# Local attention in 64-slot score tiles for all heads, in a pipeline of six transformer layers

**Profiler page.** One profiled execution on the slowest core, in us unless ns is written; L12 is line 12 of the kernel. 1 busy time (PEld: TensorE's weight loads), 2 busy tenths in 40 slices (PEclk: granted clock), 3 DMA queues, 4 the chain that ended last, 5 costly groups with the idle time before them and its releaser, 6 DMA issues. The chain is left out here.

```text
span 961.5 us, 37605 instructions; the slowest of 8 cores (954.2 to 961.5 us)
## 1 busy us (share of the span) xinstructions
PE 831.4 (86%) x14714; PEld 673.5 (70%) x14714; DVE 837.0 (87%) x3314; ACT 665.1 (69%) x2474; POOL 477.7 (50%) x480
## 2 busy tenths in 40 slices
PE   6668999989989998998999877888888888888686
PEld 2346778878878887887888755766776777776553
DVE  7567998999898899989989438999999999999675
ACT  2136999999998998998999834555554555555333
POOL 1199989989988998998998310000000000000112
PEclk9667999999999999999999975555555555555599
DMA  5102022020311202121020010000000000000000
GB/s 151 51 14 77 13 75 70 22 65 13 89 40 38 78 14 64 24 78 60 12 79 13 13 30 4 4 5 4 4 5 4 4 5 4 4 5 4 1 1 11
DMA packets 16560, 30.11 MB, mean 31 GB/s; under 512 B 4200, under 2 KB 7296, under 8 KB 16384
## 3 DMA queue, kind: packets, MB, share of 16 engines
q1 hardware_dynamic: 16384, 27.71, 10.7%
HBM read 21.15 MB, written 0.26 MB: 22 GB/s over the span
## 5 line engine op out<-in xcount | busy, mean ns | idle before, releaser
L1790 DVE TENSOR_SCALAR sb_rec_scaled_w<-sb_keep_lru_w,sb_rec_state 128x128 f32<-128x128 f32 x1024 | 246.0, 280 | 1.5
L838 ACT ACTIVATE sb_lay_prob<-ps_lay_bankS,sb_lay_nmax,sb_lay_rn 128x128 f32<-128x128 f32 x384 | 170.8, 470 | 7.9 <-DVE sb_lay_nmax L1139 6.8
L968 POOL TENSOR_TENSOR sb_lay_rn<-sb_lay_floor,sb_keep_power 128x8 f32<-128x8 f32 x96 | 160.0, 1667 | 4.2
L581 PE MATMUL ps_lay_bankA<-sb_keep_wqkv,sb_lay_xs 128*128 128x512 f32 x432 | 145.1, 449 | 19.6 <-DVE sb_lay_xs L1074 10.0
L1836 DVE TENSOR_TENSOR_SCAN sb_rec_state<-sb_rec_factor,sb_rec_state 128x2 f32<-128x2 f32 x1024 | 143.2, 159 | 9.8 <-ACT sb_rec_factor L1696 5.1
L976 POOL TENSOR_TENSOR sb_lay_rot<-sb_lay_rot,sb_lay_rotb 128x512 f32<-128x512 f32 x96 | 124.6, 1309 | 0.4 <-DVE sb_lay_rotb L1096 0.4
L581 PEld LDWEIGHTS ps_lay_bankA<-sb_keep_wqkv,sb_lay_xs 128*128 128x128 f32 x432 | 75.6, 202 | 39.0 <-DVE sb_lay_rotb L1096 18.3
L1483 PE MATMUL ps_keep_a0even<-sb_rec_factor,sb_rec_scaled_w 128*32 128x1 f32 x2040 | 72.9, 202 | 27.5 <-ACT sb_rec_factor L1696 7.3
L1483 PE MATMUL ps_keep_a0odd<-sb_rec_factor,sb_rec_scaled_w 128*32 128x1 f32 x2048 | 73.3, 202 | 23.7 <-DVE sb_rec_scaled_w L1790 4.1
L1696 ACT ACTIVATE sb_rec_factor<-ps_keep_a0even 128x1 f32<-128x1 f32 x256 | 43.8, 171 | 67.8 <-PE ps_keep_a0even L1483 64.2
L1483 PEld LDWEIGHTS ps_keep_a0even<-sb_rec_factor,sb_rec_scaled_w 128*32 128x32 f32 x2040 | 51.2, 140 | 51.2 <-DVE sb_rec_scaled_w L1790 34.8
(11 more groups left out here) (353 smaller groups left out, 2179.7 us busy)
## 6 DMA issues: line engine op xcount, KB each, us to landing
sb_keep_wraw<-att_wqkv SPq DMA_DIRECT2D x36, 256.0 KB, 5.3
sb_keep_vmix<-sb_keep_vtok SPq DMA_DIRECT2D x48, 128.0 KB, 2.3
sb_lay_wo<-att_wo SPq DMA_DIRECT2D x6, 512.0 KB, 4.5
sb_lay_w<-ffn_w SPq DMA_DIRECT2D x6, 384.0 KB, 4.9
sb_keep_wraw<-moe_w SPq DMA_DIRECT2D x6, 256.0 KB, 4.6
sb_lay_w<-ffn_w SPq DMA_DIRECT2D x6, 192.0 KB, 4.8
sb_keep_scale<-att_scale SPq DMA_DIRECT2D x6, 128.0 KB, 5.3
sb_keep_lru_w<-lru_w SPq DMA_DIRECT2D x1, 576.0 KB, 8.8
```

What stands on the lines that cost most here:

```text
L581: last = pe.matmul(bank[:, :], xs[a][:, i % 2, :], wqkv[c][:, j, :], start=(n == 0), stop=(n == 2))
L838: last = act.activation(prob[:, place, :], bankS[:, q % 2, k * P:(k + 1) * P], ACT.Exp, bias=nmax[:, place:place + 1], scale=rn[:, i % 2, ...
L968: pool.tensor_tensor(rn[:, i % 2, j, :], floor[:, i % 2, j, :], keep["power"][:, 0:1].broadcast_to([P, HB]), ALU.pow).then_inc(rn_done, 1)
L1790: dve.tensor_scalar(scaled_w[n][:, t % 2, :], w[:, W_HF[n], :], v[n][:, t:t + 1], None, ALU.mult).then_inc(kept_scaled[n], 1)
```

**Old kernel.**

| | before |
|---|---|
| median of 3 runs | 962.62 us |
| profiled execution | 963.55 us |
| its span, slowest core | 961.5 us (cores 954.2 to 961.5) |
| TensorE busy | 831.4 us (86%), weight loads 673.5 us |
| VectorE, ScalarE, GpSimd busy | 837.0, 665.1, 477.7 us |
| exponentials (L838) | 384 of 470 ns, and 384 reads of the sum of 217 ns |
| powers on GpSimd (L968) | 96 of 1,667 ns |
| transfers into `vmix` | 48 of 128 KB, 2.3 us each |

**Reference program.**

```python
DIM, DEPTH, HEADS, DIM_HEAD, WINDOW = 128, 6, 16, 64, 32

def local_attention(q, k, v):                 # b, h, n, d
    nw = n // w
    bq, bk, bv = (t.reshape(b, h, nw, w, d) for t in (q, k, v))
    def look(t):                              # the window before, and its own
        p = jnp.pad(t, ((0, 0), (0, 0), (1, 0), (0, 0), (0, 0)))
        return jnp.concatenate([p[:, :, :nw], p[:, :, 1:]], axis=3)
    bk2, bv2 = look(bk), look(bv)
    mask = (it < jb) | (it > jb + w) | (jb == -1)
    sim = jnp.where(mask, -big, jnp.einsum('bhwie,bhwje->bhwij', bq, bk2) * 8.0)
    return jnp.einsum('bhwij,bhwje->bhwie', jax.nn.softmax(sim, -1), bv2)

for i in range(DEPTH):
    x = attn_layer(shift_tokens(x), Wqkv[i], q_scale[i], k_scale[i], Wo[i]) + x   # l2norm and rotary on q, k
    x = ffn_layer(shift_tokens(x), ln_g[i], ln_b[i], W1[i], b1[i], W2[i], b2[i]) + x   # layer norm, gelu gate
```

**Change tried.** The scores of all 16 heads are formed at once, for each window of 32 queries against the 64 slots that it may see, so the tile of weights is 128 queries by 16 heads by 64 slots. The weights of a pair of heads are transposed together. V is held with the even heads apart from the odd ones, and three window copies (`vwin`) are filled by eight transfers an item, so that each value product has 64 slots of one window. The mask is that of a 32 by 64 window. VectorE takes one maximum over all heads and normalises heads 0 to 7 in one operation; GpSimd normalises heads 8 to 15 in another. The lists of all engines are rewritten; on ScalarE the three Gelus follow each other, VectorE's rotations are split into a cosine and a sine part, and there is one more step in which the pipeline drains.

```diff
-    LAST_LAG = 8
+    LAST_LAG = 9
...
-        kT = f.sb("kT", [P, NPAIR, 2, P])
+        kT = f.sb("kT", [P, NPAIR, 2 * P])
...
-        prob = f.sb("prob", [P, HEADS, P])
+        prob = f.sb("prob", [P, HEADS, SLOTS])
...
-        pT = f.sb("pT", [P, HEADS, P])
+        pT = f.sb("pT", [P, NPAIR, P])
...
-        GROUPS = [("u", 0, 5), ("t", 0, 2), ("t", 1, 2), ("t", 2, 2),
-                  ("p", 0, 3), ("p", 1, 3), ("t", 3, 2), ("p", 2, 3),
-                  ("p", 3, 3)]
+        GROUPS = [("p", 1, 4), ("u", 0, 5), ("t", 1, 2), ("t", 0, 2),
+                  ("p", 0, 3), ("t", 2, 2), ("t", 3, 2)]
...
-                sp.dma_start(vmix[0:WIN, i % 2, :], vtok[0:WIN, u, :]).then_inc(vmix_in[i % 2], 16)
-                sp.dma_start(vmix[LAST:P, i % 2, :], vtok[LAST:P, (u - 1) % UNITS, :]).then_inc(vmix_in[i % 2], 16)
+                win, filled = vwin[:, i % 2, :, :], vwin_in[i % 2]
+                sp.dma_start(win[0:DH, 0, :], vtok[DH:P, u, 0, :]).then_inc(filled, 16)
+                sp.dma_start(win[DH:P, 0, :], vtok[0:DH, u, 1, :]).then_inc(filled, 16)
+                for par in range(2):
+                    rows = par * DH
+                    sp.dma_start(win[rows:rows + DH, 1, :], vtok[WIN:LAST, u, par, :]).then_inc(filled, 16)
+                    sp.dma_start(win[rows:rows + WIN, 2, :], vtok[LAST:P, (u - 1) % UNITS, par, :]).then_inc(filled, 16)
+                    sp.dma_start(win[rows + WIN:rows + DH, 2, :], vtok[0:WIN, u, par, :]).then_inc(filled, 16)
...
+            def turn_p(s, half, lag):
+                i = item(s, lag)
+                if i is None:
+                    return
+
+                pe.wait_ge(normed[half], i + 1)
+                pairs = prob[:, :, :].rearrange("p (k b) n -> p k (b n)", b=2)
+                turn(i, "p", half, lambda k: pairs[:, half * HQ + k, :])
+
+            def scores(s, lag):
                 i = item(s, lag)
                 if i is None:
                     return
                 u = i % UNITS
 
+                pe.wait_ge(t_out, max(copies("t", j, i) for j in range(NQK)) + 1)
+                need(pe, exp_done, i * NQ)
                 if i == 0:
                     pe.wait_ge(keep["const_in"], 48)
                 rows = [slice(par * DH, (par + 1) * DH) for par in range(2)]
+                own = (i % 2) * P
                 for par in range(2):
                     pe.matmul(bankS[:, par, :], keep["pattern"][rows[par], :], keep["mask"][rows[par], min(u, 1), :], start=True, stop=False,
                               skip_group_check=True)
+                for k in range(NPAIR):
+                    for w in range(WPB):
+                        queries = slice(w * WIN, (w + 1) * WIN)
+                        if w:
+                            seen = [(0, SLOTS, own + (w - 1) * WIN)]
+                        elif u and own:
+                            seen = [(0, SLOTS, own - WIN)]
+                        elif u:
+                            seen = [(0, WIN, 2 * P - WIN), (WIN, WIN, own)]
+                        else:
+                            seen = [(WIN, WIN, own)]
+                        for to, n, at in seen:
+                            for par in range(2):
+                                last = pe.matmul(bankS[queries, par, k * SLOTS + to:k * SLOTS + to + n], qT[rows[par], k, queries],
+                                                 kT[rows[par], k, at:at + n], start=False, stop=k == NPAIR - 1, skip_group_check=True)
+                last.then_inc(s_ps, 1)
+
+            def values(s, half, lag):
+                i = item(s, lag)
+                if i is None:
+                    return
+                u = i % UNITS
+
+                pe.wait_ge(t_out, copies("p", half, i) + 1)
+                pe.wait_ge(vwin_in[i % 2], 128 * (i // 2 + 1))
+                need(pe, o_out, 2 * i + half)
+                win = vwin[:, i % 2, :, :]
+                seen = [(win[0:DH, 2, :], win[DH:P, 2, :]), (vtok[0:DH, u, 0, :], win[DH:P, 0, :]),
+                        (win[0:DH, 1, :], win[DH:P, 1, :]), (win[0:DH, 0, :], vtok[DH:P, u, 1, :])]
                 for k in range(HQ):
+                    pair = half * HQ + k
+                    for w in range(WPB):
                         for par in range(2):
+                            rows = slice(par * DH, (par + 1) * DH)
+                            last = pe.matmul(bankO[rows, k * P + w * WIN:k * P + (w + 1) * WIN], seen[w][par][:, pair * DH:(pair + 1) * DH],
+                                             pT[rows, pair, w * WIN:(w + 1) * WIN], start=True, stop=True, skip_group_check=True)
                 last.then_inc(av_ps, 1)
...
             for s in steps():
                 project_qk(s, 3, 2)
-                scores(s, 1, 3)
+                spread(s, 5)
+                u = entering(s, 6)
+                if u is not None:
+                    entry.pe_variance(pe, 2 * u)
+                scores(s, 3)
+                turn_p(s, 1, 4)
                 gates(s, 5)
                 ups(s, 5)
                 u = entering(s, 6)
                 if u is not None:
-                    entry.pe_variance(pe, 2 * u + 1)
+                    entry.pe_spread(pe, 2 * u)
                 values(s, 1, 4)
+                turn_qk(s, 1, 2)
                 project_v(s, 0, 2)
-                turn_qk(s, 0, 2)
                 ffn_output(s, 5)
                 u = entering(s, 6)
                 if u is not None:
-                    entry.pe_spread(pe, 2 * u + 1)
-                turn_qk(s, 1, 2)
+                    entry.pe_variance(pe, 2 * u + 1)
                 project_v(s, 1, 2)
                 output(s, 4)
-                turn_qk(s, 2, 2)
-                turn_p(s, 0, 3)
+                u = entering(s, 6)
+                if u is not None:
+                    entry.pe_spread(pe, 2 * u + 1)
                 project_qk(s, 0, 1)
+                turn_qk(s, 0, 2)
+                mean(s, 4)
+                project_qk(s, 1, 1)
                 u = entering(s, 6)
                 if u is not None:
                     entry.pe_candidate(pe, u)
-                mean(s, 4)
-                project_qk(s, 1, 1)
+                turn_p(s, 0, 3)
+                turn_qk(s, 2, 2)
+                project_qk(s, 2, 1)
+                turn_qk(s, 3, 2)
+                variance(s, 4)
                 u = entering(s, 5)
                 if u is not None:
                     pe.wait_ge(v_out, NV * ITEMS)
                     entry.pe_deviation(pe, u)
-                scores(s, 0, 2)
-                turn_p(s, 1, 3)
-                turn_qk(s, 3, 2)
-                variance(s, 4)
-                project_qk(s, 2, 1)
-                u = entering(s, 5)
-                if u is not None:
-                    entry.pe_variance(pe, 2 * u)
-                turn_p(s, 2, 3)
                 values(s, 0, 3)
-                spread(s, 4)
-                turn_p(s, 3, 3)
-                u = entering(s, 5)
-                if u is not None:
-                    entry.pe_spread(pe, 2 * u)
...
-                    place = q * HQ + k
-                    last = act.activation(prob[:, place, :], bankS[:, q % 2, k * P:(k + 1) * P], ACT.Exp, bias=nmax[:, place:place + 1],
-                                          scale=rn[:, i % 2, q // 2, 2 * k + q % 2:2 * k + q % 2 + 1], accum_out=psum[:, place:place + 1])
+                    act.wait_ge(t_ps, copies("p", q // 2, i - 1) + 1)
+                for k in range(q * HP, (q + 1) * HP):
+                    for par in range(2):
+                        hd, place = 2 * k + par, par * NPAIR + k
+                        last = act.activation(prob[:, hd, :], bankS[:, par, k * SLOTS:(k + 1) * SLOTS], ACT.Exp, bias=nmax[:, place:place + 1],
+                                              scale=rn[:, i % 2, hd // HB, hd % HB:hd % HB + 1], accum_out=psum[:, hd:hd + 1])
                 last.then_inc(exp_done, 1)
...
-                copy_p(s, 3, 4)
-                gelu(s, 0, 5)
-                square(s, 3, 2)
-                gelu(s, 1, 5)
-                gelu(s, 2, 5)
+                copy_o(s, 1, 4)
+                exponentials(s, 0, 3)
+                exponentials(s, 1, 3)
                 next_weights(s, (2, 3), 2)
-                copy_o(s, 1, 4)
-                exponentials(s, 2, 3)
+                copy_qk(s, 1, 2)
+                square(s, 0, 1)
                 copy_qk(s, 0, 2)
-                copy_qk(s, 1, 2)
-                exponentials(s, 3, 3)
                 u = entering(s, 7)
                 if u is not None:
                     entry.act_tanh_tanh(act, u)
+                exponentials(s, 2, 3)
                 u = entering(s, 6)
                 if u is not None:
                     entry.act_tanh(act, u)
-                copy_qk(s, 2, 2)
-                square(s, 0, 1)
-                next_weights(s, (4, 5), 2)
                 copy_p(s, 0, 3)
+                centred_square(s, 4)
+                square(s, 1, 1)
+                exponentials(s, 3, 3)
```

(129 more changed lines are left out.)

129 lines of the change are left out of this document (33 added, 96 removed).

**Outcome.** The edit cost 1.5% of the run time.

The changed kernel takes 977.45 us, median of 4 runs (973.55 to 982.83), against 962.77 us for the kernel before. The ratio is 1.0149, with an interval of 1.0121 to 1.0177: 1.5% slower. The four runs of the changed kernel differ by 9 us, those of the kernel before by 1.4 us (four runs, 961.71 to 963.14).

What follows compares the result with a forecast made beforehand. The prediction took TensorE as the bound, with GpSimd next. Minus 0.9 for transposes, scores unchanged, plus 0.6 for values and 0.2 fewer waits gave minus 0.5 us an item, 11 us over 24 items: 952 us, between 930 and 985.

Steps and rivals of the forecast that it cites:

- the sum on TensorE: TensorE's work per item in the six layers: fewer transposes, unchanged scores and longer value products, minus 0.3 us in all.
- transposes: On TensorE, eight of the sixteen weight transposes go, two groups of about 0.45 us: minus 0.9 us an item.
- the scores: On TensorE, a 0.4 us mask plus 128 records at 22 ns, 2.8 us: scores stay at 3.2 us an item.
- values: On TensorE, 128 records of half the rows at 25 ns, 3.2 us an item: plus 0.6 us.
- the term for waits: Less work on ScalarE, VectorE and GpSimd only takes waits away, put at 0.2 us an item.
- the sum of minus 0.5: TensorE's minus 0.3 us together with the waits, per item; 24 items make 11 us.
- The rival named: Value records on TensorE keep 40 ns: values 5.1 us, TensorE 1.6 us more an item, near 1000 us; slower had chance 0.32.
- the eight copies of V on an idle queue: Transfers of V: eight copies instead of two, on an idle queue, with no time added for them.

**Why the prediction was wrong.**

The prediction was 952 us, between 930 and 985, and faster; the change made the kernel slower, 977.45 us against 962.77 (ratio 1.0149), though inside the range.

**The main cause** is that the many short products of the changed kernel, the 128 records of scores an item above all, use up TensorE's instructions faster than they arrive. TensorE stands still for 0.3 to 3.4 us at a time with nothing to wait for, 9.2 us on the mean core in 20 items (from the end of the first item's attention to that of the 21st), where the kernel before has no such stall; and the low clock follows some of the stalls. Every one of the 69 stalls on the eight cores ends 0.88 to 1.56 us after a block of 16 KB of instructions has landed. With one score product a head of all 128 queries, which is 32 records instead of 128 in a block about as long (1.82 against 1.72 us), every such stall went and the kernel took 959.78 us: 17.7 us of the changed kernel's time. That kernel leaves out the scores of three of an item's four windows; it is a probe, not a better kernel. Cutting the score products in four in the kernel before, with nothing else changed, brought seven stalls of up to 4.93 us into its eight cores and made it 0.6% slower (968.79 us).

**What the sum on TensorE said.** The prediction took 0.9 us an item off for transposes, left the scores at 3.2 us, and added 0.6 us for values, minus 0.3 in all. The scores came to 2.04 us, since a record took 13.4 ns and not the 22 ns read off the 32-column products. The values took 1.99 us a block instead of 1.6, since a record took 31 ns and not 25. The two wrong sizes partly cancel and leave minus 0.7 us an item at the full clock. Over those 20 items TensorE's busy time fell from 386.6 to 379.7 us on the mean core, 0.35 us an item, the products at the low clock counted in. So the 0.3 forecast for this part came true, but in part by luck, since its two wrong sizes work against each other.

**The step that failed** is the term for waits. The prediction said that less work on the other engines "only takes waits away", 0.2 us an item, and multiplied the sum of minus 0.5 by 24 items as if all were alike (it has 11 us; 24 times 0.5 is 12). In fact TensorE's idle time in those 20 items rose from 18.7 to 29.0 us on the mean core, 0.5 us more an item instead of 0.2 less. So the 20 items took 3.4 us more (408.7 against 405.3) where the prediction's terms give 10 less. The last three items took another 6.8 us more, for which the sum had nothing. Three things lie behind this.

- The supply of instructions was never looked at. TensorE went from 14,714 to 17,858 records, and each has a weight load beside it. The profile's instruction queue carried 141 transfers of 16 KB, 2.31 MB in all, against 116 of 1.90 MB before. The Trainium skill's page Advanced Engine Details and Errata, section ISA Cache, says that a line there holds 16 KB, 256 instructions. The trace agrees: 245 to 253 records of products and weight loads go to one transfer of 16 KB, before and after the change. By the page's figure a score block of 128 products and 128 loads is, as an estimate, one line in 1.7 us.
- The turn of a layer, where the next layer's first item enters. The new list of VectorE puts a weight split of 2.14 us ahead of the rotation that TensorE waits for. TensorE idles 2.22 us once a layer, and on seven of eight cores the granted clock is then 0.50 at some of the turns, for about 10 us, which adds 3.7 us to a step of 21.3. Filling that gap with products of constants, in the kernel of one score product a head, which has no stalls, made it 9.9 us faster (959.78 to 949.93 us). Filling it in the changed kernel itself gave nothing (982.09 us): the low clock behind the turns went, but the stalls stayed, 10.3 us on the mean core and up to 6.18 us long.
- The drain. The last three items took 51.9 us from addition to addition before and 58.7 us after, on the mean core. The trace shows two likely reasons. The last item's 16 exponentials are computed together behind the Gelus, starting 5.2 us after their offsets are ready (553.42 against 548.2 us), where before half of them were done an item's part earlier. And the clock falls there too (to 0.50 on all eight cores, once or twice for 7 to 10 us; before, on none). Putting these exponentials ahead of the Gelus, in the kernel of one score product a head with the gap filled, made it worse (65.3 us against 57.5), so that the cause inside the drain is argued from the trace and not shown.

**The rival named**, that a value record keeps 40 ns and the kernel ends near 1000 us, was not what happened: 31 ns. The time ended on the other side by waits and by the low clock, not by more work of TensorE, whose busy time is the same in both profiles (831.4 and 830.7 us).

**Transfers.** The prediction put the eight copies of V on an idle queue and let them go. Without them from the third item on, the stalls fell from 9.2 to 5.4 us on the mean core, and the time to 973.12 us (ratio 1.0096 against 1.0149, with intervals that overlap). So the copies make the stalls longer; how they delay the instruction blocks was not tried. The longest stall, 6.18 us, came with a block whose transfer took 1 us but began 3.9 us after TensorE had stopped.

With the gap filled and all but two stalls (0.9 and 0.7 us) gone, in the kernel of one score product a head, the 20 items took 15.2 us less than in the kernel before, 0.76 us an item where 0.5 was forecast, and the whole kernel 949.93 us. As it leaves out the scores of three windows in four, this says what stalls and gap cost; whether a kernel that computes all scores gets there was not tried.

**What to carry to other kernels.**

Before small products are made smaller still, count TensorE's records per microsecond where they are densest, look for waits marked issue, and look whether an instruction transfer lands just before each of them ends: records are a cost of their own, apart from columns, and fewer, larger products can win though they compute more than is needed, as the kernel before does. Where a pipeline is full, a saving per item holds only for its regular steps; cost the turns and the drain by themselves, and look at what a rewritten list puts ahead of the one operation that TensorE waits for. A gap of 2 us can cost 4 us more behind it, on some cores and not on others.

**What the runs showed of the hardware that was not expected.**

- A stall marked issue ended each time 0.9 to 1.6 us after a transfer of 16 KB on the instruction queue had landed (69 stalls in the changed kernel), and such a transfer came once for 245 to 253 records of TensorE's products and weight loads.
- Short score products of 64 rows by 32 columns with 64 moving columns passed at 13.4 ns a record over eight tiles of the array; value products of 64 by 64 with 32 moving columns, which use two tiles, at 31 ns.
- A stall marked issue can last 6.18 us, inside a group of six like products, and it strikes at nearly the same place of the program on all cores, with another length on each.
- After the same wait of 2.2 us the granted clock stayed at 1.00 on one core (21.3 us for the step) and fell to 0.50 for about 10 us on others (25.0 us). With the stalls, whose length differs too, the same 20 items differ from core to core by 20 us.
- Idle products in the gap kept the clock at 1.00 behind the turns on all cores; where almost nothing else stalled, 20 items then took 389.9 to 390.6 us on every core.
